# Expert weights loaded in two ways, weights of a head in five parts, and new step orders on the engines of a gated-delta and mixture kernel

## The diff under test

- The gate and up weights of the experts (3.6 MB) are loaded ahead of the shifted masks and of the store and reload of beta; before, they came behind them, together with the down weights and `wo`.
- The down weights and `wo` are loaded in 30 pieces of up to 128 KB, two for each head, each held until the head has reached a point (`err_filled`).
- The weights of a head come in five parts (q, k, v, forget, gate), each released by its own projection; beta of a head comes in two parts.
- The loads are steps of the DMA queue's list. The load of `sel` is a step of the list as well, and in `experts` it comes ahead of that of `xl`.
- The router's steps (`route_rank`, `route_pick`, `route_turn`, `route_copy`) are spread out in the openings, behind steps of head 0.
- All engines have new orders. The order that is repeated begins at another step (so that its entries run from head slot - 1 to slot + 2), and the steps inside it stand in another sequence. In the ending, chunks of the mixture's products come among the steps of head 15. Every step is still done once for each head.

```diff
-EXPERT_LOADS = 4 * HK + -(-(FM - 1) // 4) + 1
-WO_LOADS = 4
+EXPERT_LOADS = 4 * HK + FM
+HEAD_LOADS = 2
+WO_LOADS = H
+PARTS = 5
+BETA_PARTS = 2
...
 PE_OPENING = """
-    k_proj.0:0 k_proj.1:0 f_proj:0 logits:0 route_turn:0 q_proj:0 q_sum:0 k_sum:0 v_proj.0:0 v_proj.1:0
-    gate_proj:0 k_proj.0:1 k_proj.1:1 turn_v:0 query_pairs:0 f_proj:1 pairs.0:0 q_proj:1 pairs.1:0 x.1:0
-    pairs.2:0 update.1:0 q_sum:1 x.2:0 pairs.3:0 update.2:0 k_sum:1 pairs.4:0 x.3:0 v_proj.0:1 update.3:0
...
+    f_proj:0 k_proj.0:0 logits:0 k_proj.1:0 q_proj:0 q_sum:0 k_sum:0 v_proj.0:0 v_proj.1:0 k_proj.0:1
+    gate_proj:0 turn_v:0 query_pairs:0 pairs.0:0 f_proj:1 pairs.1:0 q_proj:1 x.1:0 pairs.2:0 update.1:0
+    route_turn:0 k_proj.1:1 x.2:0 q_sum:1 update.2:0 pairs.3:0 k_sum:1 x.3:0 pairs.4:0 update.3:0 v_proj.0:1
+    x.4:0 pairs.5:0 update.4:0 v_proj.1:1 x.5:0 pairs.6:0 update.5:0 gate_proj:1 x.6:0 turn_kb:0 k_proj.0:2
...
 PE_ORDER = """
-    state.0@0 pairs.0@1 q_proj@2 rest.1@0 pairs.1@1 err.1@0 x.1@1 state.1@0 pairs.2@1 update.1@1 q_sum@2
-    rest.2@0 x.2@1 pairs.3@1 err.2@0 update.2@1 k_sum@2 state.2@0 pairs.4@1 x.3@1 v_proj.0@2 update.3@1
-    v_proj.1@2 rest.3@0 x.4@1 pairs.5@1 err.3@0 update.4@1 out.2@0 out.3@0 x.5@1 pairs.6@1 update.5@1
...
+    pairs.5@0 x.4@0 err.3@-1 gate_proj@1 update.4@0 out.3@-1 x.5@0 pairs.6@0 update.5@0 out_sum@-1 turn_kb@0
+    x.6@0 k_proj.0@2 update.6@0 query_pairs@1 turn_v@1 err.0@0 f_proj@2 state.0@0 pairs.0@1 k_proj.1@2 pairs.1@1
+    rest.1@0 q_proj@2 err.1@0 x.1@1 pairs.2@1 state.1@0 update.1@1 q_sum@2 rest.2@0 pairs.3@1 err.2@0 k_sum@2
+    x.2@1 state.2@0 update.2@1 pairs.4@1 v_proj.0@2 x.3@1 v_proj.1@2 rest.3@0 out.2@0 update.3@1"""
 PE_ENDING = """
-    update.3:15 rest.3:14 x.4:15 pairs.5:15 err.3:14 update.4:15 out.2:14 out.3:14 x.5:15 pairs.6:15 update.5:15
-    chunk_gate.1:16 out_sum:14 x.6:15 chunk_gate.2:16 update.6:15 turn_kb:15 err.0:15 chunk_gate.0:16 state.0:15
-    rest.1:15 err.1:15 state.1:15 chunk_up.0:16 rest.2:15 err.2:15 chunk_up.1:16 state.2:15 chunk_up.2:16
...
+    x.5:15 pairs.6:15 update.5:15 out.3:14 x.6:15 chunk_gate.2:16 update.6:15 turn_kb:15 err.0:15 state.0:15
+    chunk_up.0:16 rest.1:15 err.1:15 state.1:15 out_sum:14 rest.2:15 err.2:15 chunk_up.2:16 state.2:15 out.2:15
+    rest.3:15 chunk_weight.0:16 err.3:15 chunk_weight.1:16 chunk_gate.0:17 chunk_up.0:17 chunk_weight.2:16
+    out.3:15 chunk_gate.1:17 chunk_gate.2:17 chunk_up.1:17 chunk_up.2:17 out_sum:15 chunk_weight.0:17
+    chunk_weight.1:17 chunk_weight.2:17 chunk_gate.0:18 chunk_gate.1:18 chunk_up.0:18 chunk_up.1:18
+    chunk_gate.2:18 chunk_up.2:18 chunk_weight.0:18 chunk_weight.1:18 chunk_weight.2:18"""
...
 DVE_OPENING = """
-    route_shift:0 route_probs:0 route_rank:0 route_rank:1 route_rank:2 route_rank:3 route_rank:4 route_rank:5
-    route_rank:6 route_rank:7 route_pick:0 series:0 q_norm:0 f_pick:0 conv.0.1:0 conv.0.2:0 conv.0.3:0 k_norm:0
...
+    route_shift:0 route_probs:0 route_rank:0 route_rank:1 series:0 route_rank:2 q_norm:0 f_pick:0 route_rank:3
+    route_rank:4 route_rank:5 conv.0.1:0 k_norm:0 conv.0.2:0 route_rank:6 conv.0.3:0 conv.1.1:0 conv.2.1:0
+    conv.1.2:0 conv.1.3:0 conv.2.2:0 conv.2.3:0 keys_beta:0 route_rank:7 query_diag:0 decay_kb.0:0 start_early:0
+    u0:0 flip.0:0 route_pick:0 start_late:0 keep_queries.0:0 decay_kb.1:0 decay_kq.1:0 keep_queries.1:0
...
 DVE_ORDER = """
-    query_diag@1 decay_kb.0@1 start_early@1 state.0@0 start_late@1 keep_queries.0@1 u0@1 rest.1@0 flip.0@1
...
+    conv.1.1@1 decay_kq.5@0 update.4@0 conv.1.2@1 flip.4@0 spread_t@0 conv.2.1@1 spread_late@0 decay_kb.6@0
+    conv.1.3@1 conv.2.2@1 decay_kq.6@0 keys_beta@1 conv.2.3@1 decay_kb.0@1 start_early@1 query_diag@1
...
 POOL_ORDER = """
-    f_sum@2 tree@2"""
+    f_sum@-1 tree@-1"""
 SP_OPENING = """
-    load:0 load:1 load:2 spread_u:0 load:3 spread_q:0 spread_u:1 load:4"""
+    load.1:2 load.3:2 load.0:2 load.2:2 load.4:2 beta.0:2 beta.1:2 load.1:3 load.3:3 load.0:3 load.2:3
+    spread_u:0 load.4:3 load.1:4 beta.0:3 spread_q:0 load.3:4 beta.1:3 load.0:4 late.0:0 load.2:4 spread_u:1
+    late.1:0 load.4:4 load.1:5 load.3:5"""
 SP_ORDER = """
-    spread_q@0 spread_u@1 load@4"""
+    beta.0@3 spread_q@0 load.0@4 beta.1@3 late.0@0 load.2@4 spread_u@1 late.1@0 load.4@4 load.1@5 load.3@5"""
...
+            def load_part(n, i):
+                if n >= H:
+                    return
+                done, columns = ((s.q_proj, slice(0, HK * D)), (s.k_proj, slice(HK * D, 2 * HK * D)),
+                                 (s.v_proj, slice(2 * HK * D, 3 * HK * D)), (s.f_proj, slice(3 * HK * D, (3 * HK + 1) * D)),
+                                 (s.gate_proj, slice((3 * HK + 1) * D, WCOLS)))[i]
+                at_least(sp, done, n - 1)
+                sp.dma_start(weights[:, n % 2, columns], wh[n][:, columns]).then_inc(weights_loaded[n % 2], 16)
             def load_weights(n):
-                at_least(sp, s.q_proj, n - 1)
-                at_least(sp, s.gate_proj, n - 1)
-                at_least(sp, s.k_proj, n - 1)
-                at_least(sp, s.v_proj, n - 1)
-                at_least(sp, s.f_proj, n - 1)
-                sp.dma_start(weights[:, n % 2, :], wh[n]).then_inc(weights_loaded[n % 2], 16)
-            def load_beta(n):
+                for i in (1, 3, 0, 2, 4):
+                    load_part(n, i)
+            def load_beta(n, i):
                 at_least(sp, s.decay_step, DECAYS * (n - 2) + 1 if n >= 2 else 0)
-                sp.dma_start(betaT[:, n % 2, :], beta_scratch[n].partition_broadcast(P)
+                if n >= 3:
+                    sp.wait_ge(s.err_filled, NT * (n - 3) + i)
+                rows = slice(i * P // BETA_PARTS, (i + 1) * P // BETA_PARTS)
+                sp.dma_start(betaT[rows, n % 2, :], beta_scratch[n].partition_broadcast(P // BETA_PARTS)
                              ).then_inc(beta_loaded[n % 2], 16)
             wo, gate_t, up_t, down_t, expert_sel_d = expert_weights
@@ -463,6 +477,11 @@
             for b in range(BLOCKS):
                 sp.dma_start(masks_u[span(b), :, :], masks_u_d[span(b), 0:BLOCK_LEVELS, b * BLOCK // 2:(b + 1) * BLOCK // 2]
                              ).then_inc(s.masks_loaded, 16)
+            for i in range(HK):
+                for c in (0, FALL // 2):
+                    for dst, w in ((k.gate_w, gate_t), (k.up_w, up_t)):
+                        sp.dma_start(dst[:, i, c:c + FALL // 2], w.rearrange("(k p) n -> p k n", p=P)[:, i, c:c + FALL // 2]
+                                     ).then_inc(k.weights_loaded, 16)
             sp.wait_ge(s.zeros_set, 1)
             sp.wait_ge(s.masks_loaded, 16 * BLOCKS)
             for l in range(1, BLOCK_LEVELS):
@@ -471,32 +490,20 @@
             sp.wait_ge(s.beta_step, 2)
             sp.dma_start(beta_scratch[:, :], beta_s).then_inc(s.beta_stored, 16)
             sp.wait_ge(s.beta_stored, 16)
-            load_beta(0)
-            load_beta(1)
-            def by_rows(w):
-                return w.rearrange("(k p) n -> p k n", p=P)
-            half = FALL // 2
-            late_loads = [(k.gate_w[:, i, c:c + half], by_rows(gate_t)[:, i, c:c + half])
-                          for i in range(HK) for c in (0, half)]
-            late_loads += [(k.up_w[:, i, c:c + half], by_rows(up_t)[:, i, c:c + half])
-                           for i in range(HK) for c in (0, half)]
-            whole = down_t[0:(FM - 1) * P, :].rearrange("(m p) n -> p m n", p=P)
-            late_loads += [(k.down_w[:, m:min(m + 4, FM - 1), :], whole[:, m:min(m + 4, FM - 1), :])
-                           for m in range(0, FM - 1, 4)]
-            late_loads.append((k.down_w[0:REST, FM - 1, :], down_t[(FM - 1) * P:FALL, :]))
-            assert len(late_loads) == EXPERT_LOADS
+            for n in range(2):
+                for i in range(BETA_PARTS):
+                    load_beta(n, i)
             wo_by_head = wo.rearrange("(h p) n -> p h n", p=P)
-            for dst, piece in late_loads:
-                sp.dma_start(dst, piece).then_inc(k.weights_loaded, 16)
-            for h in range(0, H, H // WO_LOADS):
-                sp.dma_start(k.wo_s[:, h:h + H // WO_LOADS, :], wo_by_head[:, h:h + H // WO_LOADS, :]
-                             ).then_inc(k.wo_loaded, 16)
-            def load(n):
-                if n >= 2:
-                    load_weights(n)
-                    load_beta(n)
+            def load_late(n, i):
+                at = HEAD_LOADS * n + i
+                sp.wait_ge(s.err_filled, NT * n + 2 * (i + 1))
+                if at < FM:
+                    sp.dma_start(k.down_w[0:min(P, FALL - at * P), at, :], down_t[at * P:min((at + 1) * P, FALL), :]
+                                 ).then_inc(k.weights_loaded, 16)
+                else:
+                    sp.dma_start(k.wo_s[:, at - FM, :], wo_by_head[:, at - FM, :]).then_inc(k.wo_loaded, 16)
             def spread_queries(n):
@@ -518,17 +525,18 @@
```

(129 more changed lines are left out.)

76 lines of the change are left out of this document (9 added, 67 removed).

## What the kernel has to compute

```python
xn = _layernorm(x, axis=-1)
# attention, per head of 128: q, k = l2norm(xn @ Wq), l2norm(xn @ Wk); v = xn @ Wv
#   q, k, v = silu(causal conv of 4 taps); beta = sigmoid(xn @ Wb)
#   g = -exp(A_log) * softplus((xn @ Wfa) @ Wfb + dt_bias)
Sst = Sst * jnp.exp(gt)[..., :, None]                       # per token
err = vt - jnp.einsum('bhk,bhkv->bhv', kt, Sst)
Sst = Sst + bt[..., None, None] * kt[..., :, None] * err[..., None, :]
ot = jnp.einsum('bhk,bhkv->bhv', qt, Sst)
#   s = (rmsnorm(attn) * sigmoid((xn @ Wga) @ Wgb)) @ Wo
# mixture: 8 experts of 176 and a shared one of 352
scores = jax.nn.softmax(logits, axis=-1)
topk_scores, topk_idx = jax.lax.top_k(scores, K)            # K = 2
out_e = jnp.einsum('bsef,edf->bsed', g * u, Wd)             # g = silu(xn @ Wg), u = xn @ Wu
x = x + s * _silu(routed_out + shared_out)
```

## The kernel as it stood

| | |
|---|---|
| median of 3 runs | 512.36 us (510.82 to 515.9) |
| the profiled execution | 517.92 us; its slowest core has a span of 516.0 us (all cores: 506.4 to 516.0) |
| TensorE (PE) busy | 459.9 us, 89% of the span |
| TensorE weight load (PEld) | 322.1 us, 62% |
| VectorE (DVE) busy | 355.4 us, 69% |
| ScalarE (ACT) busy | 345.4 us, 67% |
| GpSimd (POOL) busy | 70.2 us, 14% |
| DMA | 24.34 MB, mean 47 GB/s |

### Profiler output for the unedited kernel

The page is one execution under the profiler, slowest core; times in us unless marked ns, Lnnn a source line. Parts: engine busy times, 40 slices in busy tenths (PEclk is TensorE's granted clock), DMA queues, the critical chain, the costliest instruction groups (busy, mean ns, idle before and its releaser), DMA issues. The chain is left out here.

```text
span 516.0 us, 22871 instructions; the slowest of 8 cores (506.4 to 516.0 us)
## 1 busy us (share of the span) xinstructions
PE 459.9 (89%) x9388; PEld 322.1 (62%) x9388; DVE 355.4 (69%) x995; ACT 345.4 (67%) x834; POOL 70.2 (14%) x138
## 2 busy tenths in 40 slices
PE   2766589989999999899999999999989988898997
PEld 1323346666676666666667666666667766676786
DVE  3446367978788888789888888786878895242100
ACT  2167268878787979698978888786878872463000
POOL 2011010202122030303030202020202200000000
PEclk9958579999999999899999999897999996999799
DMA  6189511112020202020211102020200000000000
GB/s 124 44 229 310 149 44 27 46 27 61 14 69 4 69 4 69 3 71 7 66 41 32 46 27 63 11 66 7 57 17 8 4 8 6 8 1 24 1 10 11
DMA packets 25706, 24.34 MB, mean 47 GB/s; under 512 B 14979, under 2 KB 20451, under 8 KB 25603
## 3 DMA queue, kind: packets, MB, share of 16 engines
q1 hardware_dynamic: 25603, 22.87, 16.7%
HBM read 21.49 MB, written 0.29 MB: 42 GB/s over the span
## 5 line engine op out<-in xcount | busy, mean ns | idle before, releaser
L548 POOL TENSOR_TENSOR f_fix<-f_series,f_pos 128x512 f32<-128x512 f32 x16 | 20.3, 1270 | 287.3 <-DVE f_series L1241 287.3
L1303 DVE TENSOR_TENSOR KB<-KB,tree 128x256 f32<-128x256 f32 (+1 forms) x112 | 48.9, 437 | 13.6 <-PE pair_p L701 7.3
L1314 DVE TENSOR_TENSOR KQ<-KQ,tree 128x384 f32<-128x384 f32 x96 | 51.9, 540 | 0.0
L558 POOL TENSOR_TENSOR tree<-tree 128x384 f32<-128x384 f32 (+2 forms) x96 | 43.9, 457 | 49.4 <-ACT tree L992 43.2
L1073 ACT ACTIVATE X<-solve_p 128x64 f32<-128x64 f32 (+1 forms) x96 | 24.3, 253 | 26.9 <-PE solve_p L754 25.7
L652 PE MATMUL fv_p<-xnT,weights 128*128 128x512 f32 x64 | 40.6, 722 | 0.5 <-DVE f_series L1241 0.5
L1227 DVE SCALAR_TENSOR_TENSOR acc_k<-proj,par,acc_k 128x511 f32<-128x511 f32 (+2 forms) x48 | 35.9, 748 | 3.7 <-ACT acc_k L943 0.9
L1043 ACT ACTIVATE pairT<-pair_p 128x64 f32<-128x64 f32 x64 | 14.7, 229 | 32.8 <-PE pair_p L701 32.2
L754 PE MATMUL solve_p<-T,pairT 32*32 32x16 f32 x2048 | 31.5, 185 | 5.6 <-issue 5.2
L701 PE MATMUL pair_p<-KQ,KB 128*32 128x16 f32 (+1 forms) x2048 | 31.9, 196 | 4.5 <-issue 3.8
L1227 DVE SCALAR_TENSOR_TENSOR acc_v<-fv_p,par,acc_v 128x511 f32<-128x511 f32 (+2 forms) x48 | 35.5, 740 | 0.3
(11 more groups left out here) (199 smaller groups left out, 1118.1 us busy)
## 6 DMA issues: line engine op xcount, KB each, us to landing
weights<-in_wh SPq DMA_DIRECT2D x16, 512.0 KB, 3.8
betaT<-beta_scratch SPq DMA_DIRECT2D x16, 256.0 KB, 3.4
wo_s<-in_wo SPq DMA_DIRECT2D x4, 512.0 KB, 9.1
gate_w<-in_gate_t SPq DMA_DIRECT2D x4, 440.0 KB, 9.6
up_w<-in_up_t SPq DMA_DIRECT2D x4, 440.0 KB, 10.6
down_w<-in_down_t SPq DMA_DIRECT2D x3, 512.0 KB, 13.3
AqT<-Aq_blocks SPq DMA_DIRECT2D x64, 8.0 KB, 2.3
V_tok<-in_x SPq DMA_DIRECT2D x1, 512.0 KB, 4.1
```

Of the source, the lines that this page charges most:

```text
L558: pool.tensor_tensor(decays(n, l + 1).unsqueeze(2), of[:, :, 0:1], of[:, :, 1:2], ALU.mult).then_inc(s.tree_step, 1)
L1303: dve.tensor_tensor(early, early, of[:, 0:last // (2 * L), 1:2].broadcast_to([P, last // (2 * L), L]), ALU.mult).then_inc(s.decay_step, 1)
L1314: dve.tensor_tensor(late, late, of[:, :, 0:1].broadcast_to([P, (KQT * P - first) // (2 * L), L]), ALU.mult).then_inc(s.decay_step, 1)
```

## Expected

TensorE was taken to set the pace nearly everywhere. From 512.4 us, 8 (opening gaps), 3 (clock), 2 (ending) and 2 (middle) came off, giving 497.4, about 498 us, range 488 to 509.

## On the chip

Faster: a run takes 2.6% less time than it did.

The kernel after takes 501.21 us (median of 5 runs, 496.5 to 502.91) against 512.36 us before (median of 5 runs, 510.78 to 516.0): ratio 0.9738, 95% interval 0.9677 to 0.9799. Both kernels ran again on another chip: 502.44 against 518.38 us, ratio 0.966 (0.9528 to 0.9792). Ratios leave out slow executions: those in which the cores of one die ran longer at a lower clock, or that took over 1.5% more than the fastest of the same kernel.

The account below looks back on a forecast made before the run.

Parts of the forecast that it names:

- Two stalls without a visible wait are instruction fetches behind 7 MB of loads: Opening: TensorE's gaps of 2.57 and 5.92 us, with DMA 98% and 87% busy, read as fetches behind expert-weight loads.
- The opening gives 8 us by its gaps and 3 by the clock: Opening: 8 us counted from three gaps of 14.75 us; 3 us from a higher clock between 30 and 60 us.
- Half of the loads move to 13 to 27 us, where TensorE has little to do: Opening: half of the 7 MB of loads moves to about 13 to 27 us, the rest spreads over the heads.
- The router's work stays with VectorE, so its gap of 6.26 us counts for little: Opening: TensorE's 6.26 us gap before the router's transpose; VectorE's remaining router work is one reason to count only 8 us.
- The early loads delay beta: Opening: early loads delay the beta store, one reason to count 8 us of the 14.75 us of gaps.
- At the full clock the middle can only win its idle time, 3%, of which 2 us come: Middle: TensorE busy 48.42 of 50 us, so new orders win at most 3% of some 350 us; 2 us taken.
- The ending gives 2 us, as chunks among the steps of heads 14 and 15 fill TensorE's idle time: Ending, 430 to 450 us: TensorE idle 2.58 of 20 us at clock 0.77; chunks may fill that, 2 us.
- The rival: the repeated order costs 0.6 us more for each head: Head 0 starts as late as before; 13 heads cost 8 us more, giving 520 us; chance of slower 0.09.

## Looking back

### Why the kernel became faster, and the prediction's points

The time fell from 512.4 to 501.2 us, 2.6% (3.4% on another chip). The main cause is the opening: from 14 us to the first product of head 0's state pass it takes 49.9 us instead of 62.3 (means of the eight cores), 12.4 of the 18.6 us by which the one profile of before and that of after differ. The middle runs from there to the same product of head 15, the ending from that to the first output product (`y`). Two parts of the change made it, in nearly equal shares. With the expert loads of after put into the kernel before, the opening fell by 6.8 us; with all else of after and the old expert loads, by 5.3; the sum, 12.1, is nearly what both together gave.

- *Two stalls without a visible wait are instruction fetches behind 7 MB of loads.* Right. The DMA view of the kernel before (core 5), from 48 to 50 us, has one packet of the instruction queue among a full set of load packets:

```profile
q1 hardware_dynamic: 664, 0.65, 100.8%
q8 instruction: 1, 0.02, 3.2%
```

  TensorE stood from 49.1 to 51.7 us. The next such packet lies between 58 and 60 us, and TensorE stood from 55.2 to 61.1. The view doesn't name the packet's engine; the traces of all runs and cores do by its place. From 30 us on TensorE has 245 gaps of 1 us and more without a visible wait in eight profiles. Every one of them ends 1.16 to 1.64 us after a packet of this queue was through, while such packets start 4.5 us apart in the median. What the bulk delays is the packet's start, not its transfer of about 1 us: in the kernel before the second packet starts, on each of the eight cores, when TensorE has done exactly 699 matmuls and weight loads and stands; with the new loads and the old orders it starts at 501 to 634 of the same program. The gaps of 1 us and more in the opening sum to 7.5 us per core before (6.3 to 8.8), 1.5 with the new loads alone (0 to 3.7), 5.2 with the old loads put back in the kernel after, and 0.9 after. The page has 76 packets of 1.25 MB together on that queue, 16 KB each. The Trainium skill, "Runtime: NRT & Kernel Launch", section "Instruction fetch mechanics", says that a sequencer streams its program through a DMA queue of its own in blocks of 16 KiB, and the size agrees. It adds that crossing a block is mostly hidden; here most of the 76 packets of a core left no such gap, and the two in the opening of before did, on all eight cores.
- *The opening gives 8 us by its gaps and 3 by the clock.* Nearly right (11 against 12.4): TensorE's idle time there fell by 7.7 us and its busy time by 4.7, as the clock rose from 0.77 to 0.86. The gaps that closed are the fetches, by 6.7 us; in place of the router's wait of 6.26 us stands one of 5.38 for VectorE.
- *Half of the loads move to 13 to 27 us, where TensorE has little to do.* Misread: in the kernel before TensorE is busy for 7.00 us of the 7 from 13 to 20 us, and for 1.96 of the next 7. Little hung on it: with these loads left behind beta and the others spread out the opening was 1.3 us longer than with them early.
- *The router's work stays with VectorE, so its gap of 6.26 us counts for little.* This was too low. With the router's steps put back at the head of the lists the opening grew by 5.5 us, to 55.4 (4.3 by the median of the cores). TensorE then waits for 7.11 us at its transpose and some 3.3 at the projection of head 1, instead of 5.38 there alone. VectorE does the same work in both, but in the kernel after behind steps of head 0 that others wait for.
- *The early loads delay beta.* Right, and small: VectorE waited for it for 1.9 to 4.3 us on the eight cores (3.4 on the slowest), before for no more than 0.5 us on any, and TensorE 1.8 behind it.
- *At the full clock the middle can only win its idle time, 3%, of which 2 us come.* This step failed, in its mechanism; that 4.3 us came against the 2 of the sum is no support for it. The idle time of TensorE in the middle rose, from 16.5 to 19.7 us, and yet the middle became 4.3 us shorter, since the same matmuls were busy for 341.5 us instead of 349.1. The one stretch that I had read (250 to 300 us) ran at 1.00; over the whole middle and all cores the granted clock was 0.96 before and 0.99 after. The new repeated orders leave 11 gaps of 1 us and more without a visible wait on eight cores between 90 and 420 us, the old ones 20. Up to 395 us TensorE spent 10.7 us per core at the lower clock level before and 2.6 after. From there to the end of the middle it was 17.5 and 8.1 us, most of it behind waits for VectorE and ScalarE and not for instructions: in four cores of before a stretch of 23.9 us begins between waits of 0.76 and 1.06 us, in four of after one of 13.7 to 17.1 us begins 3 us behind a wait of 0.74 us. Whether that second half of the gain is the orders' was not tested.
- *The ending gives 2 us, as chunks among the steps of heads 14 and 15 fill TensorE's idle time.* It gave 1.9, but not in this way: idle time fell by 0.2 us (3.4 to 3.2), and busy time by 1.6 us at a clock of 0.97 instead of 0.94. The number was luck. The load of `sel` is 2.99 us of the slowest core's chain before and not in that of after, but TensorE itself waited only some 1.5 us for it, on three of eight cores.
- *The rival: the repeated order costs 0.6 us more for each head.* It didn't hold for the new orders. Under the old orders the loads cost 5.7 us of such a loss, where the rival had 8: the middle went from 365.5 to 371.2 us, with 32 such gaps instead of 20, and the kernel with the new loads alone was 1.0% slower than before (0.4 to 1.5%), in spite of an opening 6.8 us shorter.

So the loads need the orders: the loads alone 1.0% slower, all else alone 1.6% faster (1.1 to 2.1%), both together 2.6 to 3.4% faster. Why the pieces make more gaps under the old orders and not under the new was not settled. They don't move the blocks: TensorE's program is the same with either loads, and the gaps come back at the same packets, as at the one that starts behind some 7490 matmuls and weight loads, with gaps of 1.07 or 1.34 us on five cores of before and six with the new loads. What the old orders cost in the middle is sure in its direction (349 us busy before, 351 and 353 in the two kernels with pieces under the old orders, against 342 and 341 in the two profiles of after), not to the microsecond.
